# Attention 1: the bf16 high part of the split row maxima is written by ScalarE instead of VectorE

## The chip, the cores and the metric

The program runs on all 8 cores of one Trainium2 chip. Each core holds 8 of the 64 sequences and its own copy of the weights; the cores don't exchange data. The metric is the device time of the slowest core in microseconds, median over repeated executions. Engines are named as in the profile: PE (TensorE), DVE (VectorE), ACT (ScalarE), POOL (GpSimd) and SP (SyncE), which here issues most DMAs. An engine works through its own instructions strictly in program order and meets the others only at semaphores, so an instruction that waits holds up everything behind it on its engine.

## The reference

A sequence is 16 image tokens (16x16 patches of a 64x64 image through a linear layer) and 128 text tokens of width 256. Two blocks follow, each added to its input. The change is inside the softmax of the first one:

```
h = concat(patch_embed(x), txt)                          # 64 x 144 x 256
h = h + attn(layernorm(h))
h = h + ffn(layernorm(h))

def attn(x):                                             # 16 heads of width 16
    qkv = (x @ qkv_w.T + qkv_b).reshape(b, n, 16, 48)
    q, k, v = split(qkv, 3, axis=-1)
    a = softmax(q @ k.T * 16 ** -0.5, axis=-1)
    return (a @ v) @ fc_w.T + fc_b + x

def ffn(x):                                              # second attention, then 8 + 1 experts
    x = x + attention_rope_latent(rmsnorm(x))
    return x + shared_expert(rmsnorm(x)) + top2_of_8_experts(rmsnorm(x))
```

## The kernel before

The program has three stages in a row: embedding and attention 1 (until about 181 us of the profiled execution), attention 2 (until about 348 us) and the experts. The code of the stages is in "parts" (`A` is attention 1, `B` attention 2, `M` the experts), whose functions issue a few instructions on one engine each. The order on every engine is written out by hand at the end of the program, one loop over the sequences `s` for each engine (PE from L1847, DVE from L1987, ACT from L2110, POOL from L2232). Within one turn of the loops, PE computes scores and weighted values of sequence s while other parts already work on s+1, s+2 and s+3: `u = s + 2` is the sequence whose queries and keys are projected, `m = s + 3` the one whose layer norm is computed. When these run past the last sequence, parts of attention 2 for its first sequences stand in their place; on ACT at s = 6 these are `rope_raw`, `square` and `nope_high` of B.

Attention 1 handles a sequence in 4 groups of 4 heads. PE works on bf16 pieces, so that a float32 value is a sum of bf16 parts. The softmax needs the negated maximum of each score row, and the kernel feeds it into a second score product (transposed, keys on the partitions) as extra rows of the stacked operand `a_stacks`. The path of such a maximum, in two halves of two head groups each, is:

1. `scores` (PE, L339 and L343): score rows of group g in PSUM.
2. `maxima` (DVE, L446 and L448): negated row maxima of group g, `a_nmax` and `a_nmax_rem`.
3. `split_max` (DVE) for a half: L457 writes the second plane of `a_nmax` from the remainder rows, L461 casts both planes to bf16 (the high part), and L463 subtracts the high part from the float32 value and writes the low part. All are 128 partitions by 8 or 16 elements.
4. `turn_max` (PE, L356 and L357): turns both parts onto rows of PSUM.
5. `max_rows` (ACT, L538): copies these rows to bf16 (`a_nt`).
6. `spread_max` (DVE, L472, once per group): writes them into the operand `a_stacks`.
7. `scores_t` (PE, L372 and L376), `exps` (ACT, L545 and L546), `weigh` (PE, L386 and L388), `out_even` (ACT, L478) and `out_odd` (DVE, L486).

PE can't start the transposed scores of a half before step 6 is done for it. The first half (groups 0 and 1) is split between `maxima(1)` and `maxima(2)` on DVE, while PE issues `scores(2)`, the second part of the projection of sequence u (`project_qk`, L309) and `scores(3)`, then `turn_max`. The second half is split after `maxima(3)`; PE issues `scores_t(0)`, `scores_t(1)` and `fc` of the sequence before (L401) and then `turn_max`. At s = 6, DVE has `nope_low` (L980) and `v_out` (L1005) of attention 2 between `maxima(2)` and `spread_max(0)`; `nope_low` waits for `nope_high` of ACT (L1073, L1076), and PE projects the values of attention 2 (L827) once `nope_low` has written its part, before `scores_t(0)`. The DMA waits of SP in this stage come from `stack`: it writes the parts of Q and K to DRAM and reads them back stacked; its instructions are not moved.

## Time and profile before

| what | value |
|---|---|
| median of 3 runs | 453.53 us (451.66 to 454.42) |
| the profiled execution, its own time | 454.89 us |
| span of its slowest core (core 4) | 453.0 us |
| spans of the 8 cores | 441.5 to 453.0 us |
| mean granted TensorE clock, by core | 0.931 to 0.962 of full speed |
| attention 1, from its first score product to its last | about 41 to 181 us |

How to read it: the span runs from the first to the last instruction of a core in one profiled execution; the execution's own time is 1.9 us longer than the span of the slowest core. Instruction times are of core 4. A start is in us from the start of the span, the number behind it is the duration in us. In rows of the timeline, a bracket gives the idle time of the engine before the instruction and what ended it. The granted clock of 1.00 is 2.4 GHz, and of 0.50 it is 1.2 GHz.

### The profile page before, as it was taken

Reading aid. Unit: us, or ns where it says so; the run is one execution under the profiler, and the core shown is the slowest. Engines: PE = TensorE matmul, PEld = TensorE weight load, DVE = VectorE, ACT = ScalarE, POOL = GpSimd, SP = SyncE. Lnnn points to the kernel's source line nnn. Section 1 sums busy time; section 2 is a strip of 40 time slices with the busy share of each in tenths; the row PEclk is TensorE's granted clock in tenths of the full one; section 3 lists DMA queues with packets and bytes.
Section 4 is the critical chain, followed back from the end, with each engine's and each line's share of the span. In section 5 each row is a group of like instructions: output and inputs, shape, how many; then the busy total and the mean of one; then the engine's idle time right before and its main releaser. Section 6 shows DMA issues by size and latency. Waiting matters only on the chain.

```text
span 453.0 us, 10014 instructions; the slowest of 8 cores (441.5 to 453.0 us)
## 1 busy us (share of the span) xinstructions
PE 396.9 (88%) x3808; PEld 316.6 (70%) x3808; DVE 247.1 (55%) x687; ACT 226.7 (50%) x513; POOL 158.6 (35%) x182
## 2 busy tenths in 40 slices
PE   4195599999989859899999999999799999999997
PEld 3083365666667525878778777878578888898886
DVE  5143557887777592737557474836363443544323
ACT  1033446755664524666667685766735453343221
POOL 3136324544333330515252432324342533343221
PEclk9677879999989865999999999999999999999999
DMA  7938761364344102033523334131200000000101
GB/s 166 236 121 195 141 119 51 85 119 84 73 82 102 32 22 58 21 89 105 141 73 111 80 98 99 56 93 41 67 1 1 2 0 1 35 1 0 37 0 36
DMA packets 26495, 32.56 MB, mean 72 GB/s; under 512 B 6268, under 2 KB 19740, under 8 KB 26448
## 3 DMA queue, kind: packets, MB, share of 16 engines
q1 hardware_dynamic: 25296, 31.07, 28.4%
q0 software_dynamic: 1152, 0.85, 1.3%
q8 instruction: 31, 0.51, 0.5%
q14 instruction: 16, 0.13, 0.1%
HBM read 18.54 MB, written 4.72 MB: 51 GB/s over the span
## 4 chain that ended last, share of the span: by engine, by line
PE 48%; DVE 18%; issue 11%; ACT 10%; DMA 6%; POOL 5%; SPq 2%; DVEq 0%; POOLq 0%; ACTq 0%
PE psum L1369 11%; PE psum L1394 6%; PE psum L937 3%; PE psum L386 3%; DMA a_spill<-a_part 3%; DVE a_nmax L446 3%; PE psum L388 3%; DMA h<-in_txt 2%; PE psum L401 2%; POOL b_roped_lo L1161 2%; PE psum L827 2%; ACT b_stack_b L1100 2%; PE psum L1379 2%; PE psum L372 2%; DVE m_up L1412 1%
## 5 line engine op out<-in xcount | busy, mean ns | idle before, releaser
L1369 PE MATMUL psum<-m_xn,m_up 128*128 128x384 f32 x324 | 61.6, 339 | 0.0
L1369 PEld LDWEIGHTS psum<-m_xn,m_up 128*128 128x128 f32 x324 | 56.2, 188 | 1.1 <-issue 0.8
L1564 POOL TENSOR_TENSOR m_hidden<-m_hidden,m_hidden 128x384 fp32r<-128x384 f32 x26 | 26.4, 1015 | 65.2 <-ACT m_hidden L1543 65.2
L1543 ACT ACTIVATE m_hidden<-m_hidden 128x384 fp32r<-128x384 f32 x26 | 13.7, 526 | 53.1 <-PE psum L1394 42.1
L1477 DVE TENSOR_TENSOR m_gated<-psum,m_silu 128x384 f32<-128x384 f32 x23 | 12.8, 558 | 44.3 <-PE psum L1369 28.6
L1155 POOL TENSOR_TENSOR b_with_cos<-b_raw,b_rope_cos 128x720 f32<-128x720 f32 x8 | 13.7, 1713 | 63.0 <-ACT b_raw L1082 63.0
L1394 PE MATMUL psum<-m_hidden,m_down 128*128 128x384 f32 x156 | 33.6, 352 | 0.0
L1394 PEld LDWEIGHTS psum<-m_hidden,m_down 128*128 128x128 f32 x156 | 26.0, 188 | 4.2 <-issue 4.0
L446 DVE TENSOR_REDUCE a_nmax<-psum 128x4 f32<-128x576 f32 x32 | 24.0, 752 | 6.5 <-PE psum L343 6.2
L545 ACT ACTIVATE a_prob<-psum 128x576 f32<-128x576 f32 x32 | 20.9, 652 | 11.3 <-PE psum L376 10.9
L1172 POOL TENSOR_TENSOR b_ot<-b_ouz,b_rz 128x576 f32<-128x576 f32 x8 | 14.8, 1844 | 24.4 <-ACT b_rz L1133 24.4
L309 PE MATMUL psum<-a_xn,a_wqk 128*128 128x144 f32 x128 | 21.8, 323 | 1.4 <-DVE a_xn L416 1.4
L1116 ACT ACTIVATE b_prob<-psum 128x512 f32<-128x512 f32 x32 | 18.9, 590 | 7.4 <-PE psum L885 7.4
L1010 DVE TENSOR_REDUCE b_nmax<-psum 128x4 f32<-128x512 f32 x32 | 21.1, 680 | 2.1 <-PE psum L845 2.1
L372 PE MATMUL psum<-a_stacks 128*128 128x144 bf16 x128 | 15.0, 246 | 7.3 <-DVE a_stacks L472 6.6
L339 PE MATMUL psum<-a_stacks 96*128 96x144 bf16 x128 | 15.1, 247 | 7.1 <-DMA a_stacks<-a_spill 3.7
L587 POOL TENSOR_TENSOR a_rest<-a_qk,a_part 128x288 f32<-128x288 f32 x16 | 11.7, 734 | 26.3 <-ACT a_part L525 26.2
L309 PEld LDWEIGHTS psum<-a_xn,a_wqk 128*128 128x128 f32 x128 | 19.3, 217 | 2.2 <-DVE a_xn L416 1.7
L818 PE MATMUL psum<-b_xr,b_wq_rope 128*128 128x144 f32 x128 | 18.5, 299 | 2.1 <-DVE b_xr L972 2.1
L386 PE MATMUL psum<-a_probrem,a_vrem 128*128 128x144 f32 x64 | 20.1, 403 | 0.1
L818 PEld LDWEIGHTS psum<-b_xr,b_wq_rope 128*128 128x128 f32 x128 | 16.9, 197 | 3.6 <-DVE b_xr L972 3.2
L1100 ACT ACTIVATE b_stack_b<-b_stacks 128x512 bf16<-128x512 f32 x32 | 18.2, 617 | 1.7 <-DMA b_stacks<-b_roped_lo 1.7
(247 smaller groups left out, 1027.4 us busy)
## 6 DMA issues: line engine op xcount, KB each, us to landing
a_stacks<-a_spill SPq DMA_DIRECT2D x64, 72.0 KB, 3.5
b_stacks<-b_nope SPq DMA_DIRECT2D x64, 72.0 KB, 2.1
a_spill<-a_part SPq DMA_DIRECT2D x24, 144.0 KB, 2.9
a_stacks<-a_spill SPq DMA_DIRECT2D x16, 144.0 KB, 3.5
b_stacks<-b_roped_hi SPq DMA_DIRECT2D x32, 72.0 KB, 2.1
b_stacks<-b_roped_lo SPq DMA_DIRECT2D x32, 72.0 KB, 2.1
m_raw_up<-in_up SPq DMA_DIRECT2D x4, 512.0 KB, 3.9
m_raw_down<-in_down SPq DMA_DIRECT2D x4, 256.0 KB, 4.0
```

The source lines that it names most:

```text
L309: mm = pe.matmul(ps[:, 4 + which, t * T:(t + 1) * T], wqk[:, k, 2 * which + t, :], xn[n % STAGES][:, k, :], start=(k == 0), stop=(k == DT ...
L372: pe.matmul(b[:, j // 2, (j % 2) * T:(j % 2 + 1) * T], stacked(s, 1, h, 0, P), stacked(s, 0, h, 0, T), start=True, stop=True)
L386: pe.matmul(b, v_place(p, g), prob_rem[g % 2][:], start=True, stop=False)
L446: dve.tensor_reduce(nmax[:, 0, HPG * g:HPG * g + HPG].rearrange("p (b j) -> p b j", b=2), two_heads(b).rearrange("p b (j k) -> p b j k", j ...
L545: act.activation(prob[g % 2][:].rearrange("p (b j) q -> p b (j q)", b=2), two_heads(b), ACT.Exp, scale=HD1 ** -0.5)
L818: mm = pe.matmul(ps[:, 4 + g // 3, (g % 3) * T:(g % 3 + 1) * T], w, xr[:, k, :], start=(k == 0), stop=(k == DT - 1))
L1010: dve.tensor_reduce(nmax[:, HPG * G:HPG * G + HPG], ps[:, G % 2, :].rearrange("p (m k) -> p m k", m=HPG), AX.X, ALU.max, negate=True).then ...
L1100: act.activation(stack_b[:, own, :], places(p)[:, own, 0:P].bitcast(F32), ACT.Copy).then_inc(sem["cast"], 1)
L1116: act.activation(prob_of(s, G)[:], ps[:, 4 + G % 2, :].rearrange("p (m q) -> p m q", m=HPG), ACT.Exp, scale=0.125).then_inc(sem["exp"], 1)
L1369: mm = pe.matmul(gu[b][w][:, 0:width], up_parts[a][:, i, k, w, :], xn_parts[p][x][:, k, :], start=(j == 0 and k == 0), stop=(j == 2 and k ...
L1394: mm = pe.matmul(y[t][:, 0:width], down_parts[a][:, i, t * P:(t + 1) * P], hidden_parts[b][x][:], start=(i == 0 and j == 0), stop=(i == AL ...
L1564: pool.tensor_tensor(hidden_parts[b][1][:], hidden[b][:], hidden_parts[b][0][:].bitcast(F32), ALU.subtract).then_inc(sem["lo"], 1)
```

## The change

The cast L461 leaves `split_max` of DVE and becomes a part of ACT's own, `high_max`, with the same input, output, shape and semaphore (`nm2`). It is a ScalarE Copy, a function that the neighbouring instructions use too. ACT gets it directly ahead of `max_rows` of the same half, 16 times in the program. DVE keeps its wait on `nm2` ahead of the subtraction, which was a wait for its own instruction and is now a wait for ACT. `high_max` waits for `nm1` (L457 done) and, as L461 did, for `nmt` (the turn of the half before).

```diff
--- before
+++ after
@@ split_max (dve)
         dve.tensor_tensor(nmax[:, 1, own].rearrange("p (g j) -> p g j", j=HPG), spread(nmax_rem[:, g], 2, HPG),
                           spread(quadrant[:], 1, n), ALU.mult).then_inc(sem["nm1"], 1)
-        dve.wait_ge(sem["nm1"], done + 1)
-        need(dve, sem["nmt"], done)
-        dve.tensor_copy(nmax_parts[:, :, 0, own], nmax[:, :, own]).then_inc(sem["nm2"], 1)
         dve.wait_ge(sem["nm2"], done + 1)
         dve.tensor_tensor(nmax_parts[:, :, 1, own], nmax[:, :, own], nmax_parts[:, :, 0, own],
                           ALU.subtract).then_inc(sem["nm3"], 1)
@@ new part
+    def high_max(act, s, half):
+
+        done, own = PAIRS * s + half, slice(half * HEADS // 2, (half + 1) * HEADS // 2)
+        act.wait_ge(sem["nm1"], done + 1)
+        need(act, sem["nmt"], done)
+        act.activation(nmax_parts[:, :, 0, own], nmax[:, :, own], ACT.Copy).then_inc(sem["nm2"], 1)
@@ ACT's order
                         B.rope_raw(act, 0)
                         B.square(act, 1)
                         B.nope_high(act, 0)
+                    A.high_max(act, s, 0)
                     A.max_rows(act, s, 0)
...
                     A.exps(act, s, 0)
                     A.exps(act, s, 1)
+                    A.high_max(act, s, 1)
                     A.max_rows(act, s, 1)
```

ACT's instructions of sequence 2 before, from the projection outputs of the sequence u (L517) to `max_rows` of the second half (L538):

```order
L517 ACTIVATE a_qk<-psum,a_bqk 128x144 x2
L538 ACTIVATE a_nt<-psum 32x144
L508 ACTIVATE a_ln_var<-psum,eps 128x144
L510 ACTIVATE a_rstd<-a_ln_var 128x144
L525 ACTIVATE a_part<-a_qk 128x288
L545 ACTIVATE a_prob<-psum 128x576
L546 ACTIVATE a_probrem<-psum 128x144
L545 ACTIVATE a_prob<-psum 128x576
L546 ACTIVATE a_probrem<-psum 128x144
L538 ACTIVATE a_nt<-psum 32x144
```

The same stretch of ACT now; the new instruction is L535, and the lines behind it have other numbers (L514 was L517, L542 was L538, L549 and L550 were L545 and L546):

```order
L514 ACTIVATE a_qk<-psum,a_bqk 128x144 x2
L535 ACTIVATE a_nmax_parts<-a_nmax 128x2x8
L542 ACTIVATE a_nt<-psum 32x144
L505 ACTIVATE a_ln_var<-psum,eps 128x144
L507 ACTIVATE a_rstd<-a_ln_var 128x144
L522 ACTIVATE a_part<-a_qk 128x288
L549 ACTIVATE a_prob<-psum 128x576
L550 ACTIVATE a_probrem<-psum 128x144
L549 ACTIVATE a_prob<-psum 128x576
L550 ACTIVATE a_probrem<-psum 128x144
L535 ACTIVATE a_nmax_parts<-a_nmax 128x2x8
L542 ACTIVATE a_nt<-psum 32x144
```

The cast of the first half stands behind the projection outputs, that of the second half behind both exponentials. Nothing else moved. DVE at sequence 6 before, from the maxima of group 1 to the copies of `spread_max`:

```order
L446 TENSOR_REDUCE a_nmax<-psum 128x4
L448 TENSOR_REDUCE a_nmax_rem<-psum 128x1
L457 TENSOR_TENSOR a_nmax<-a_nmax_rem,a_quadrant 128x8
L461 CAST a_nmax_parts<-a_nmax 128x2x8
L463 TENSOR_TENSOR a_nmax_parts<-a_nmax,a_nmax_parts 128x2x8
L446 TENSOR_REDUCE a_nmax<-psum 128x4
L448 TENSOR_REDUCE a_nmax_rem<-psum 128x1
L980 TENSOR_TENSOR b_nope<-psum,b_nope_b 128x288 x2
L1005 COPY b_v<-psum 128x64
L472 COPY a_stacks<-a_nt 32x4x144 x2
```

The same stretch of DVE now (L460 was L463, L984 was L980):

```order
L446 TENSOR_REDUCE a_nmax<-psum 128x4
L448 TENSOR_REDUCE a_nmax_rem<-psum 128x1
L457 TENSOR_TENSOR a_nmax<-a_nmax_rem,a_quadrant 128x8
L460 TENSOR_TENSOR a_nmax_parts<-a_nmax,a_nmax_parts 128x2x8
L446 TENSOR_REDUCE a_nmax<-psum 128x4
L448 TENSOR_REDUCE a_nmax_rem<-psum 128x1
L984 TENSOR_TENSOR b_nope<-psum,b_nope_b 128x288 x2
L1009 COPY b_v<-psum 128x64
L469 COPY a_stacks<-a_nt 32x4x144 x2
```

DVE has one instruction fewer. Everything from L460 on stands behind ACT's cast, which at sequence 6 stands behind L1077 and L1080 (before: L1073 and L1076).

## Rows read from the trace of the kernel before

**Rows 1.** The page: busy time, share of the span and instructions of each engine.

```profile
PE 396.9 (88%) x3808; PEld 316.6 (70%) x3808; DVE 247.1 (55%) x687; ACT 226.7 (50%) x513; POOL 158.6 (35%) x182
```

**Rows 2.** The chain that ended last, in order of time: start, us, what.

```profile
85.81 0.74 DVE a_nmax_parts L461
...
146.78 0.72 ACT b_nope_b L1073 x2
147.53 0.83 DVE b_nope L980 x2
148.40 1.09 PE psum L827 x8
```

**Rows 3.** Groups by line: the two DVE instructions on the high part (busy us, mean ns).

```profile
L461 DVE CAST a_nmax_parts<-a_nmax 128x16 bf16<-128x16 f32 x16 | 7.3, 457 | 0.5
...
L463 DVE TENSOR_TENSOR a_nmax_parts<-a_nmax,a_nmax_parts 128x16 bf16<-128x16 f32 x16 | 6.2, 389 | 0.6
```

**Rows 4.** Groups by line, ACT: its smallest activation.

```profile
L1524 ACT ACTIVATE m_ratio<-m_diff 128x3 f32<-128x3 f32 x3 | 0.6, 204 | 1.0 <-DVE m_diff L1439 0.9
```

**Rows 5.** Timeline of DVE, sequence 2: the split of both halves.

```profile
81.80 0.35 DVE L457 TENSOR_TENSOR a_nmax<-a_nmax_rem,a_quadrant 128x8 f32<-128x8 f32 x1
...
82.39 0.71 DVE L463 TENSOR_TENSOR a_nmax_parts<-a_nmax,a_nmax_parts 128x16 bf16<-128x16 f32 x1
83.03 0.74 DVE L446 TENSOR_REDUCE a_nmax<-psum 128x4 f32<-128x576 f32 x1
...
84.02 0.53 DVE L472 COPY a_stacks<-a_nt 32x576 bf16<-32x576 bf16 x2
...
85.81 0.73 DVE L461 CAST a_nmax_parts<-a_nmax 128x16 bf16<-128x16 f32 x1
86.58 0.17 DVE L463 TENSOR_TENSOR a_nmax_parts<-a_nmax,a_nmax_parts 128x16 bf16<-128x16 f32 x1
```

**Rows 6.** Timeline of ACT, sequence 2: ahead of each max_rows.

```profile
82.39 0.65 ACT L517 ACTIVATE a_qk<-psum,a_bqk 128x144 f32<-128x144 f32 x2
...
86.28 0.31 ACT L546 ACTIVATE a_probrem<-psum 128x144 f32<-128x144 f32 x1
```

**Rows 7.** Timeline of POOL, sequence 2: the instruction beside the second cast.

```profile
85.71 0.80 POOL L416 TENSOR_TENSOR a_xn<-a_xc,a_rstd 128x288 f32<-128x288 f32 x1
```

**Rows 8.** Timeline of PE: turn_max of sequence 2, second half, and fc of sequence 3.

```profile
86.81 0.23 PE L356 MATMUL psum<-ident,a_nmax_parts 128*32 128x128 bf16 x1
...
100.02 1.90 PE L401 MATMUL psum<-a_ot,a_fcw 128*128 128x144 f32 x8
```

**Rows 9.** Timeline of DVE and ACT, sequence 6, first half.

```profile
146.74 0.29 DVE L448 TENSOR_REDUCE a_nmax_rem<-psum 128x1 f32<-128x144 f32 x1
...
147.53 0.68 ACT L1076 ACTIVATE b_nope<-b_nope_b 128x576 fp32r<-128x576 bf16 x1
```

**Rows 10.** Timeline of ACT, DVE and POOL, sequence 0.

```profile
49.79 0.63 ACT L517 ACTIVATE a_qk<-psum,a_bqk 128x144 f32<-128x144 f32 x2
...
50.77 0.53 DVE L472 COPY a_stacks<-a_nt 32x576 bf16<-32x576 bf16 x2 [2.94 <-ACT a_nt L538]
...
53.35 0.78 POOL L581 TENSOR_TENSOR a_res<-h,a_xn 128x288 f32<-128x288 f32 x1
```

**Rows 11.** Timeline of ACT and DVE, sequence 5, first half.

```profile
127.52 0.63 ACT L517 ACTIVATE a_qk<-psum,a_bqk 128x144 f32<-128x144 f32 x2
...
127.74 0.75 DVE L446 TENSOR_REDUCE a_nmax<-psum 128x4 f32<-128x576 f32 x1
```

**Rows 12.** Timeline of POOL and DVE, sequence 7, first half.

```profile
165.94 1.54 POOL L1161 TENSOR_TENSOR b_roped_lo<-b_roped,b_roped_b 128x720 fp32r<-128x720 f32 x1
...
166.04 1.48 DVE L461 CAST a_nmax_parts<-a_nmax 128x16 bf16<-128x16 f32 x1
```

**Rows 13.** Timeline of DVE: spread_max of sequences 3 and 4, first half.

```profile
98.60 0.53 DVE L472 COPY a_stacks<-a_nt 32x576 bf16<-32x576 bf16 x2
...
114.46 0.53 DVE L472 COPY a_stacks<-a_nt 32x576 bf16<-32x576 bf16 x2
```

More of the change, by code:

```diff
@@ L629, in attention1 @@
         out_even, out_odd, sums, residual, max_rows, inv_std)
-    stage.square = square
+    stage.square, stage.high_max = square, high_max
     stage.copy_keys_rem, stage.spread_max = copy_keys_rem, spread_max
```

## The prediction

> **What bounds the kernel now.** I read the page's busy shares first, then the chain that ended last, then the timelines of the engines around each cast. The busy shares say that VectorE is not short of time: DVE 55%, ACT 50%, PE 88% of the span [rows 1]. So moving work off VectorE is worth nothing as such; what counts is who waits for the moved instruction. The chain shows that there is something to wait for: the cast L461 stands on it with 0.74 us in sequence 2, as it does in most second halves, and at sequence 6 the chain runs ScalarE L1073, VectorE L980, TensorE L827 [rows 2]. Attention 1 is a ring of short steps PE, DVE, ACT; a step that slips moves all that follows. The only DMAs waited for in this stage hang on ScalarE's and GpSimd's instructions of the same ring, so they slip along with it.
>
> How long the cast itself takes: 16 casts were busy 7.3 us, 457 ns each on the mean [rows 3], but in the second half of sequence 2 one ran from 85.81 to 86.54 beside a GpSimd instruction that ran from 85.71 to 86.51 [rows 5, 7], while the subtraction after it, of the same shape, took 0.17 us [rows 5]. So an undisturbed one is 0.17 us and the rest is waiting until GpSimd is through. The subtraction is exposed in the same way: 0.71 us at 82.39 against 0.17 us at 86.58 [rows 5]. The Trainium skill ("SBUF — State Buffer", section on the two separate sides) says that VectorE and GpSimd share a port pair as an exclusive lock, and that VectorE instructions with two SBUF inputs take part too. By that, taking the cast away doesn't end the exposure, since the subtraction stays; the sum by the rule is the same as by the rows.
>
> **The change part by part.** It removes 16 casts from DVE, adds 16 activations to ACT and turns DVE's wait for itself into a wait for ACT. No DMA, no matmul and nothing of GpSimd is moved.
>
> *Price of the activation.* The trace of before has no 128x16 activation. The smallest is 128x3 with 204 ns [rows 4]; from above the second exponential, 128x144, bounds it with 0.31 us [rows 6]. I take 0.20. The handoff between two engines I take as 0.04 us, which is about what lies between the subtraction's end (86.75) and TensorE's turn at 86.81 [rows 5, 8]. By the Trainium skill ("ScalarE: Activation LUTs", section on what ACT_TABLE_LOAD costs) 16 elements would cost 199 ns, and back-to-back activations overlap by 93 ns; by that the sum would be 4.45 us instead of 4.75.
>
> *First half, sequences 1 to 4.* ACT is in the middle of L517, which ends at 83.04 (82.39 + 0.65) [rows 6], while L457 is done at 82.15 (81.80 + 0.35) [rows 5]. The cast can start at about 83.07, ends at 83.27, and the subtraction runs 83.31 to 83.48 (GpSimd is free by then, so 0.17 instead of 0.71). Behind it on DVE waits `maxima(2)`, L446, which started at 83.03, 0.07 before the subtraction's end, and now starts at 83.41: 0.38 late without overlap on ACT, 0.28 with it. I take 0.30. Behind L446 come L448 and `spread_max`, L472 at 84.02 [rows 5], for which TensorE waits with idle hands before the transposed scores. So 0.30 us each, four times: 1.2 us. The same pattern repeats in each of these sequences.
>
> *Second half, sequences 1 to 4.* ACT ends both exponentials at 86.59 (86.28 + 0.31) [rows 6], 0.05 after the old cast's end at 86.54. Cast to 86.82, subtraction 86.86 to 87.03 instead of 86.58 to 86.75: 0.28 late, 0.18 with overlap; I take 0.20. TensorE's turn L356 started 0.06 after the subtraction [rows 5, 8], so it has no slack, and `weigh` stands behind it. In sequence 3 `fc` ran at the low clock for 1.90 us until 101.92 [rows 8] and hides it. Three times 0.20: 0.6 us. What covers the other sequences' second halves (5, 6 and 7) is the same late `fc`; without that cover they cost 0.2 each.
>
> *Sequence 0.* ACT's L517 ends only at 50.42 (49.79 + 0.63) and DVE's L472 starts at 50.77 [rows 10]. Cast to 50.65, subtraction to 50.86, L446 from 50.79, and 0.99 us later (83.03 to 84.02 [rows 5]) L472 at 51.78: 1.0 us late. Part comes back in the second half: there the old subtraction waited for GpSimd's L581 until 54.13 (53.35 + 0.78) [rows 10], and L581 itself moves only with ACT, about 0.7. I take 0.7 (from 0.65 to 1.0).
>
> *Sequence 5.* L517 ends at 128.15, cast to 128.38, subtraction from 128.42, L446 from 128.52 instead of 127.74 [rows 11]: 0.78, with overlap 0.68. I take 0.7.
>
> *Sequence 6, the largest term.* The cast stands on ACT behind `nope_high`, whose last instruction L1076 ends at 148.21 (147.53 + 0.68) [rows 9]; the old cast, subtraction and L446 were through to L448 at 146.74. Cast 148.24 to 148.44, subtraction from 148.48, L446 from 148.58, L448 0.67 later at 149.25, ended at 149.54. Only then comes L980, which started at 147.53 and for which TensorE waited with L827 at 148.40 [rows 2]: it starts at about 149.5. That is 1.95 us, straight on the chain.
>
> *Sequence 7, a gain.* The old cast met GpSimd's L1161 and took 1.48 us, to 167.52 [rows 12], and the subtraction came after it. ACT is free before that; the subtraction then takes the wait for L1161 and ends when the old cast did: one subtraction less, 0.4 us (0.39 mean [rows 3]).
>
> Sum: 1.2 + 0.6 + 0.7 + 0.7 + 1.95 - 0.4 = 4.75 us. On the profiled execution this makes the span 453.0 + 4.75 = 457.8 and its own time 454.89 + 4.75 = 459.6; on the median of the runs, 453.53, it makes 458.3. Bounds of the unknown costs: where the cast starts 0.1 us before its neighbour's end and takes no more than VectorE's own 0.17 us, the ten late places give 4.1; without any overlap and with 0.31 us per activation 6.8. A gain is excluded by the order on ACT, save for the case below.
>
> The Trainium skill ("Perfetto Trace Analysis", "Optimizing Scalar/DVE Operations") advises to move work from VectorE to ScalarE when VectorE is saturated; at 55% it is not, so the rule speaks against a gain, as the rows do.
>
> **The rivals.**
> - *Low clock.* TensorE's idle time in front of the transposed scores grows. The granted clock already falls in places: `fc` of sequence 3 took 1.90 us, and the period from one first `spread_max` to the next was 15.86 us from sequence 3 to 4, against 14.58 from 2 to 3 [rows 5, 13]. One such stretch costs 1.3 us. More idle time may bring one to three of them: 459.6 to 462.2. Against it: the slot 2 to 3 has the same idle time as 3 to 4 and didn't fall.
> - *Relief of VectorE, the one that ends not slower.* The place is the second half. If ACT took the cast when L457 is done instead of behind the exponentials, the subtraction would start about 0.5 us sooner than the old one, since the wait for GpSimd is gone. Four such gains (sequences 0, 1, 2, 4) are 2.1 us; with the 0.4 of sequence 7 against the 1.95 of sequence 6 that is -0.55 us, 453.0. It decides where the exponentials end: they would have to be through by about 86.0. They ended at 86.59 [rows 6], and ACT's order is fixed.
> - *Sequence 6 is hidden.* If TensorE or ScalarE had slack behind L980, the 1.95 us would vanish: 4.75 - 1.95 = 2.8 us, 456.3. Against it: L980 and L827 are on the chain itself [rows 2].
> - *The change doesn't do what it says*, because ScalarE's Copy needed another table: the neighbours on ACT include Copies and exponentials without a load between them, so this I leave at nothing.
>
> **How the numbers follow.** A measurement of this kernel tells about 1% from no change, so 4.5 us; slower begins at 458.07, right beside the forecast. Forecast 45%, a little over half of it above that bound (25%); low clock 28%, all slower; sequence 6 hidden 15% and relief 12%, both within 1% but for 3% that I leave to a true gain. That gives slower 53%, same 44%, faster 3%. The forecast's own range is 4.1 to 6.8 us, 457.6 to 460.3. The range goes down into the case of sequence 6 hidden, to 455.0, and up to the low clock's end, 462.0.
>
> **What would show it.** On the profile after: a 128x16 activation of about 0.20 us; the first-half `maxima(2)` waiting for ScalarE on DVE, about 0.3 to 0.4 us later behind L517's end; the subtraction at 0.17 us in first halves of sequences 1 to 4; the period of an undisturbed sequence 15.1 us instead of 14.58; at sequence 6 a gap of over 3 us on DVE ahead of the subtraction, and L980 (now L984) almost 2 us behind the end of L1077 rather than right after it; DVE busy down by some 7 us. I am wrong if the period stays at 14.6, if TensorE's L827 isn't late, or if the time is below 455.

## The result and the profile after

The changed kernel takes 458.77 us (median of 6 runs, 457.33 to 460.65) against 452.89 us of the kernel before (6 runs on the same chip, 451.31 to 455.10). The ratio is 1.0135, 95% interval 1.0103 to 1.0168: slower by about 6 us. Some executions had the cores of one die at a lower granted clock and took up to 7% longer; ratios, intervals, mean spans and low-clock times in this text leave these out, while the medians in us include them, so a ratio is not the quotient of the two medians beside it. A second measurement on another chip, told below as e13, gave 1.0139 (1.0098 to 1.018). The profiled execution took 458.36 us; its slowest core, core 6, spans 456.6 us. The instruction times below are of core 6 unless another is named, so differences between instructions are compared with before, not their starts.

The page of the profile after, its busy shares:

```profile
PE 399.4 (87%) x3808; PEld 319.4 (70%) x3808; DVE 237.5 (52%) x671; ACT 228.9 (50%) x529; POOL 158.7 (35%) x182
```

Against [rows 1], VectorE has 9.6 us less to do, ScalarE 2.2 us more, and the program is longer. That is the first thing to see: a busy sum that falls says nothing as long as its engine wasn't the bound.

The groups by line show where the time went (busy us, mean ns of one, then the idle time just before them and what ended it):

```profile
L535 ACT ACTIVATE a_nmax_parts<-a_nmax 128x16 bf16<-128x16 f32 x16 | 3.5, 219 | 0.4 <-DVE a_nmax L457 0.4
L460 DVE TENSOR_TENSOR a_nmax_parts<-a_nmax,a_nmax_parts 128x16 bf16<-128x16 f32 x16 | 3.7, 234 | 20.0 <-ACT a_nmax_parts L535 20.0
L356 PE MATMUL psum<-ident,a_nmax_parts 128*32 128x128 bf16 x16 | 4.1, 259 | 9.3 <-DVE a_nmax_parts L460 9.3
```

The activation costs 219 ns, and only 0.4 us in all was spent waiting for VectorE, at one of the 16 places: at the other 15 the input was there when ScalarE came to the cast. VectorE in turn stood idle 20.0 us ahead of the 16 subtractions, where it had stood 0.6 us before [rows 3], and TensorE 9.3 us ahead of the turn, where it had stood 5.6 us before. So the wait isn't made of the cast. It is made of what stands ahead of the cast on ScalarE.

The timeline of VectorE in sequence 2 after the change:

```profile
82.97 0.35 DVE L457 TENSOR_TENSOR a_nmax<-a_nmax_rem,a_quadrant 128x8 f32<-128x8 f32 x1
84.34 0.17 DVE L460 TENSOR_TENSOR a_nmax_parts<-a_nmax,a_nmax_parts 128x16 bf16<-128x16 f32 x1 [1.03 <-ACT a_nmax_parts L535]
84.44 0.75 DVE L446 TENSOR_REDUCE a_nmax<-psum 128x4 f32<-128x576 f32 x1
...
85.43 0.53 DVE L469 COPY a_stacks<-a_nt 32x576 bf16<-32x576 bf16 x2
...
87.00 0.19 DVE L457 TENSOR_TENSOR a_nmax<-a_nmax_rem,a_quadrant 128x8 f32<-128x8 f32 x1
88.14 0.17 DVE L460 TENSOR_TENSOR a_nmax_parts<-a_nmax,a_nmax_parts 128x16 bf16<-128x16 f32 x1 [0.95 <-ACT a_nmax_parts L535]
```

The timeline of ScalarE beside it:

```profile
83.55 0.65 ACT L514 ACTIVATE a_qk<-psum,a_bqk 128x144 f32<-128x144 f32 x2
84.09 0.22 ACT L535 ACTIVATE a_nmax_parts<-a_nmax 128x16 bf16<-128x16 f32 x1
...
87.69 0.31 ACT L550 ACTIVATE a_probrem<-psum 128x144 f32<-128x144 f32 x1
87.86 0.24 ACT L535 ACTIVATE a_nmax_parts<-a_nmax 128x16 bf16<-128x16 f32 x1
```

And TensorE, which waits behind both:

```profile
84.57 0.23 PE L356 MATMUL psum<-ident,a_nmax_parts 128*32 128x128 bf16 x1 [0.63 <-DVE a_nmax_parts L460]
...
85.79 0.42 PE L372 MATMUL psum<-a_stacks 128*128 128x144 bf16 x4 [0.54 <-DVE a_stacks L469]
...
86.86 1.25 PE L401 MATMUL psum<-a_ot,a_fcw 128*128 128x144 f32 x8
88.37 0.23 PE L356 MATMUL psum<-ident,a_nmax_parts 128*32 128x128 bf16 x1 [0.26 <-DVE a_nmax_parts L460]
```

In the first half L457 is through at 83.32, but ScalarE is busy with the projection outputs until 84.20; the cast starts 0.11 us before their end and the subtraction 0.03 us after its own release. In the second half both exponentials stand ahead (until 88.00), and TensorE, through with `fc` (L401) at 88.11, idles 0.26 us. The same waits of TensorE before, in the same sequence:

```profile
83.16 0.23 PE L356 MATMUL psum<-ident,a_nmax_parts 128*32 128x128 bf16 x1 [0.38 <-DVE a_nmax_parts L463]
...
84.38 0.42 PE L372 MATMUL psum<-a_stacks 128*128 128x144 bf16 x4 [0.54 <-DVE a_stacks L472]
```

So the wait that grew in the first half is the one ahead of the turn (L356), from 0.38 to 0.63 us. The one ahead of the transposed scores (L372) stayed at 0.54 us: both ends of it moved back together. Ahead of the second turn it was 0.12 us before [rows 8] and is 0.26 us now.

The subtraction itself has become short, 0.17 instead of 0.71 us in the first half [rows 5]: by the time ScalarE lets it run, GpSimd is done.

The large single wait is at sequence 6. VectorE first, then ScalarE, then TensorE:

```profile
147.38 0.17 DVE L457 TENSOR_TENSOR a_nmax<-a_nmax_rem,a_quadrant 128x8 f32<-128x8 f32 x1
150.89 0.17 DVE L460 TENSOR_TENSOR a_nmax_parts<-a_nmax,a_nmax_parts 128x16 bf16<-128x16 f32 x1 [3.33 <-ACT a_nmax_parts L535]
150.98 0.75 DVE L446 TENSOR_REDUCE a_nmax<-psum 128x4 f32<-128x576 f32 x1
...
151.86 0.81 DVE L984 TENSOR_TENSOR b_nope<-psum,b_nope_b 128x288 fp32r<-128x288 f32 x2
```

```profile
149.32 0.71 ACT L1077 ACTIVATE b_nope_b<-psum 128x288 bf16<-128x288 f32 x2 [1.98 <-PE psum L804]
150.07 0.68 ACT L1080 ACTIVATE b_nope<-b_nope_b 128x576 fp32r<-128x576 bf16 x1
150.66 0.20 ACT L535 ACTIVATE a_nmax_parts<-a_nmax 128x16 bf16<-128x16 f32 x1
```

```profile
152.72 1.59 PE L831 MATMUL psum<-b_wkva,b_xr 128*128 128x32 f32 x8 [0.93 <-DVE b_nope L984]
```

L984 begins 1.83 us behind the end of L1077 (150.03); before, the same pair was 0.03 us apart (147.50 to 147.53) [rows 2]. The chain that ended last now passes through the cast at this place (start, us, what):

```profile
149.32 0.72 ACT b_nope_b L1077 x2
...
150.66 0.21 ACT a_nmax_parts L535
...
150.89 0.17 DVE a_nmax_parts L460
151.06 0.67 DVE a_nmax L446
151.73 0.21 DVE a_nmax_rem L448
151.94 0.74 DVE b_nope L984 x2
152.68 0.04 issue
152.72 1.60 PE psum L831 x8
```

Sequence 7, the one place where the change gains:

```profile
170.61 0.80 DVE L457 TENSOR_TENSOR a_nmax<-a_nmax_rem,a_quadrant 128x8 f32<-128x8 f32 x1
172.18 0.74 DVE L460 TENSOR_TENSOR a_nmax_parts<-a_nmax,a_nmax_parts 128x16 bf16<-128x16 f32 x1 [0.77 <-ACT a_nmax_parts L535]
172.84 0.74 DVE L446 TENSOR_REDUCE a_nmax<-psum 128x4 f32<-128x576 f32 x1
```

From L457 to the next L446 it is 2.23 us, against 2.65 us before: 0.42 us less.

A clean measure of all this is the period from the first `spread_max` of a sequence to that of the next, on all 8 cores. Where the granted clock is full, it repeats within 0.03 us:

| interval | before | after | difference |
|---|---|---|---|
| sequences 1 to 2, 2 to 3, 3 to 4, each | 14.58 | 14.98 | 0.40 |
| 4 to 5 | 14.28 | 15.07 | 0.79 |
| 5 to 6 | 19.82 | 21.70 | 1.88 |

The 21.70 us have 0.5 us of low clock in them, as no core of this profile had a full clock there; in e6, told below, one had, with 21.65 us.

But not all periods are undisturbed. The windows of two neighbouring periods of the profile after (us, busy time and instructions of each engine, then the granted clock, DMA share and GB/s):

```profile
85.43:100.41 14.98, 13.54 (x156) 9.38 (x156) 10.36 (x37) 9.53 (x29) 6.80 (x10) 1.00 0.32 81
100.41:116.57 16.16, 15.00 (x156) 10.52 (x156) 10.35 (x36) 9.52 (x29) 6.79 (x10) 0.89 0.60 98
```

The second has the same matmuls as the first, at a granted clock of 0.89 on the mean, and is 1.18 us longer. Its `fc` shows why: 2.24 us at the low level where an undisturbed one takes 1.25.

```profile
101.83 2.24 PE L401 MATMUL psum<-a_ot,a_fcw 128*128 128x144 f32 x8
```

Before, 5 of the 32 periods from sequence 1 to 5 (four on each of 8 cores) were such long ones; after, 15 of 32.

### The profile page after: what moved, and what is told of

The parts are those of the page before. It is cut to its first block, busy times and chain, and to the rows that moved or that the text cites. A ratio compares the mean times of both kernels' runs of the same rounds, so it can differ in the third digit from the quotient of the medians.

```text
span 456.6 us, 10014 instructions; the slowest of 8 cores (449.5 to 456.6 us)
## 1 busy us (share of the span) xinstructions
PE 399.4 (87%) x3808; PEld 319.4 (70%) x3808; DVE 237.5 (52%) x671; ACT 228.9 (50%) x529; POOL 158.7 (35%) x182
## 4 chain that ended last, share of the span: by engine, by line
PE 56%; DVE 13%; ACT 11%; issue 9%; POOL 4%; DMA 4%; SPq 2%; DVEq 0%; ACTq 0%; POOLq 0%
PE psum L1373 11%; PE psum L1398 6%; PE psum L941 3%; PE psum L386 3%; PE psum L401 3%; PE psum L388 2%; DMA a_spill<-a_part 2%; PE psum L309 2%; PE psum L372 2%; PE psum L831 2%; DMA h<-in_txt 2%; POOL b_roped_lo L1165 2%; PE psum L1383 2%; PE psum L804 1%; ACT b_stack_b L1104 1%
## 5 line engine op out<-in xcount | busy, mean ns | idle before, releaser
L446 DVE TENSOR_REDUCE a_nmax<-psum 128x4 f32<-128x576 f32 x32 | 24.1, 752 | 6.8 <-PE psum L343 6.4
L549 ACT ACTIVATE a_prob<-psum 128x576 f32<-128x576 f32 x32 | 20.9, 652 | 12.3 <-PE psum L376 11.8
L372 PE MATMUL psum<-a_stacks 128*128 128x144 bf16 x128 | 15.6, 254 | 4.5 <-DVE a_stacks L469 3.6
L386 PE MATMUL psum<-a_probrem,a_vrem 128*128 128x144 f32 x64 | 18.9, 382 | 0.4 <-ACT a_probrem L550 0.4
L884 PE MATMUL psum<-b_stacks,b_roped_hi 128*128 128x512 f32 x32 | 19.2, 600 | 0.0
```

The lines of the kernel that those rows point to most:

```text
L372: pe.matmul(b[:, j // 2, (j % 2) * T:(j % 2 + 1) * T], stacked(s, 1, h, 0, P), stacked(s, 0, h, 0, T), start=True, stop=True)
L386: pe.matmul(b, v_place(p, g), prob_rem[g % 2][:], start=True, stop=False)
L446: dve.tensor_reduce(nmax[:, 0, HPG * g:HPG * g + HPG].rearrange("p (b j) -> p b j", b=2), two_heads(b).rearrange("p b (j k) -> p b j k", j ...
L549: act.activation(prob[g % 2][:].rearrange("p (b j) q -> p b (j q)", b=2), two_heads(b), ACT.Exp, scale=HD1 ** -0.5)
L884: pe.matmul(b, roped_hi[p][:, GROUPS, 0:P], q, start=False, stop=False)
```

## The experiments

Three numbers are told of each run: the ratio to the kernel before on the same chip, the undisturbed periods, and, for most, what became of the mean span of a core (over its 8 cores), which is steadier than the slowest core's. The standard error of a difference of two mean spans is 0.2 to 0.5 us, that of a difference in low-clock time 1 to 2 us. Low-clock time is worked out from each run's list as 2 x (1 - mean granted clock) x span, since the lower level is half of the upper. For the changed kernel, measured again as e13, it is 52.1 us a core against 41.7 before.

### Sequence 6 alone, and all but it (e1, e2)

In e1 the cast goes to ScalarE at sequence 6, first half, and stays on VectorE everywhere else; e2 is the reverse (`return s == seqs - 2 and half == 0`).

```diff
--- after
+++ e1
+    def by_dve(s, half):
+        return not (s == seqs - 2 and half == 0)
@@ split_max (dve)
+        if by_dve(s, half):
+            dve.wait_ge(sem["nm1"], done + 1)
+            need(dve, sem["nmt"], done)
+            dve.tensor_copy(nmax_parts[:, :, 0, own], nmax[:, :, own]).then_inc(sem["nm2"], 1)
         dve.wait_ge(sem["nm2"], done + 1)
@@ high_max (act)
+        if by_dve(s, half):
+            return
```

> Only the first-half cast of sequence 6 is on ScalarE, the other 15 are VectorE's. Theory (queue position): the cast stands behind nope_high and moves VectorE's L980 and TensorE's L827 about 2 us back, all of it on the chain: +1.9 to +2.1 us on the kernel before, ratio 1.0045. Rival (the step is hidden by slack behind it): below +0.5 us, ratio 1.001 or less. Rival (low clock is most of the loss): +0.5 to +3, with more low-clock stretches right behind sequence 6.

> All casts but the first-half one of sequence 6 are on ScalarE. Theory: the changed kernel's loss of about 6.1 us less the 2 us of sequence 6: +4 us, ratio 1.009, periods of 14.98 us in sequences 1 to 4 as in the changed kernel. Rival (sequence 6 hidden): the whole loss stays, ratio 1.0135. Rival (the steady sequences cost little and the clock the rest): the same ratio, but with the number of long periods (16.1 us instead of 14.98) that the changed kernel has.

e1 took 457.95 us against 452.58, ratio 1.0106 (1.006 to 1.0152). VectorE on core 4 of e1:

```profile
141.55 0.17 DVE L461 TENSOR_TENSOR a_nmax<-a_nmax_rem,a_quadrant 128x8 f32<-128x8 f32 x1
145.06 0.17 DVE L468 TENSOR_TENSOR a_nmax_parts<-a_nmax,a_nmax_parts 128x16 bf16<-128x16 f32 x1 [3.34 <-ACT a_nmax_parts L545]
```

The wait is the one of the changed kernel, 3.34 us, and the period from 5 to 6 goes from 19.82 to 21.71, while the others stay at 14.58 and 14.28. So one cast of 0.2 us costs 1.89 us by its place. The mean span rose by 3.4 us, not by 1.9, and low-clock time from 41.4 to 47.7 us: the rest came with it. In the profiled executions 0.8 us of it stand in the period behind, from 6 to 7 (mean over the cores 20.0 us against 19.2), with 12.7 us of low clock in it against 9.4.

e2 took 459.30 us against 452.58, ratio 1.0174 (1.0131 to 1.0216), where 1.009 was expected. Its periods are those of the changed kernel (14.98, 15.08), and the one from 5 to 6 is 19.87 where undisturbed. Yet the mean span rose by 6.0 us, nearly as much as with sequence 6. In the profiled execution 7 of 8 cores had over 6 us of low clock between sequences 5 and 6, and periods of 22.15 to 24.03 us in place of 19.87. The changed kernel has low clock there too, but less: 4.4 us on the mean of its cores (5.9 in e13) against 7.3 in e2 and 2.1 before. So the mean period there is 22.55 us against 22.99 (23.44 in e13): of the 1.9 us saved, 1.0 to 1.5 us were given back at the same place.

### First halves alone, second halves alone (e3, e4)

The same edit with `by_dve` returning `half == 1` (e3: ScalarE casts all first halves) and `half == 0` (e4: all second halves).

> First-half casts on ScalarE, second-half casts on VectorE. Theory: four steady sequences at 0.3 us, 0.7 to 1.0 in sequence 0, 0.7 in 5, 2.0 in 6, minus 0.4 in 7, so +4.2 to +4.5 us and a period of 14.87 us, ratio 1.0095 without further low-clock stretches, 1.012 with them. Rival (second halves carry the loss, as they wait behind both exponentials): +1 us or less.

> Second-half casts on ScalarE, first-half casts on VectorE. Theory: 0.1 to 0.2 us in each of sequences 1, 2 and 4 and nothing elsewhere, period 14.7 us, +0.3 to +0.8 us, ratio 1.0015. Rival (relief of VectorE pays where GpSimd had held up the cast): no change or up to 1 us faster. Rival (idle time of TensorE lowers the clock even for so little): over +1.5 us with more long periods.

e3 took 459.30 us against 452.58, ratio 1.0156 (1.0123 to 1.0189), mean span 6.8 us above before; periods 14.83 and 14.93. First halves thus cost 0.25 us in sequences 2 to 4 and 0.65 in sequence 5. e4 took 453.98 us, ratio 1.0029 (1.0003 to 1.0055), mean span 1.1 us above before; periods 14.73 and 14.43, so a second half costs 0.15 us. The two add up to what the changed kernel shows: 0.25 + 0.15 = 0.40, and 0.65 + 0.15 = 0.80. A second half of e4 in the timeline of VectorE, core 0:

```profile
83.03 0.20 DVE L461 TENSOR_TENSOR a_nmax<-a_nmax_rem,a_quadrant 128x8 f32<-128x8 f32 x1
84.17 0.18 DVE L468 TENSOR_TENSOR a_nmax_parts<-a_nmax,a_nmax_parts 128x16 bf16<-128x16 f32 x1 [0.94 <-ACT a_nmax_parts L545]
```

Low-clock time rose to 51.0 us in e3 and stayed at 41.9 in e4. Nearly all of the loss is in the first halves (sequence 6 among them), where TensorE's wait ahead of the turn grows from 0.38 to 0.63 us.

### The same cast earlier in ScalarE's queue (e5)

If the place in the queue is the cause, and not the hand-over between engines, the cast on ScalarE should cost nothing when it stands further ahead.

```diff
--- after
+++ e5
                         A.first_part(act, u, 0)
+                        A.high_max(act, s, 0)
                         A.qk_out(act, u, 1)
...
                         B.square(act, 1)
+                        A.high_max(act, s, 0)
                         B.nope_high(act, 0)
-                    A.high_max(act, s, 0)
+                    else:
+                        A.high_max(act, s, 0)
...
                     A.exps(act, s, 0)
-                    A.exps(act, s, 1)
                     A.high_max(act, s, 1)
+                    A.exps(act, s, 1)
```

> As the changed kernel, but ScalarE takes each cast earlier: in first halves ahead of the second projection output (at sequence 6 ahead of nope_high), in second halves between the two exponentials. Theory (place in ScalarE's queue is the cause of the waits): the steady period falls from 14.98 us back to 14.4 to 14.6 and sequence 6 loses its 1.9 us, so about the time of before, ratio 0.998 to 1.002. Rival (handing the value over and back costs by itself): the period stays above 14.8 us, ratio above 1.005. Rival (relief of VectorE): under 14.3 us, ratio below 0.995.

It took 453.28 us against 452.46, ratio 1.0004 (0.9981 to 1.0028). The periods are 14.40 (0.18 less than before), 14.73 from 4 to 5 (0.45 more) and 19.87. Three gains of 0.18 and one loss of 0.45 make about nothing, as measured (mean span 0.3 us below before), and low-clock time stayed (42.6 against 42.8 us). The loss is at sequence 5: before, TensorE hadn't waited there for the first turn; now it waits 0.71 us, as the cast stands behind `first_part`, and the subtraction behind it takes 0.70 instead of 0.18 us. So the loss of the changed kernel hangs on the order of ScalarE, not on the hand-over to another engine.

Why the gain is only 0.18 us shows in the second half, core 4, first VectorE, then GpSimd:

```profile
79.19 0.19 DVE L457 TENSOR_TENSOR a_nmax<-a_nmax_rem,a_quadrant 128x8 f32<-128x8 f32 x1
79.67 0.48 DVE L460 TENSOR_TENSOR a_nmax_parts<-a_nmax,a_nmax_parts 128x16 bf16<-128x16 f32 x1 [0.28 <-ACT a_nmax_parts L535]
```

```profile
79.32 0.80 POOL L416 TENSOR_TENSOR a_xn<-a_xc,a_rstd 128x288 f32<-128x288 f32 x1
```

The subtraction is released at 79.67 and runs until 80.15, 0.03 us behind the end of GpSimd's L416 at 80.12: it has inherited the cast's wait for GpSimd. This is the exposure that [rows 5, 7] show for the cast. The rule that the prediction weighed (the Trainium skill, "SBUF — State Buffer", the section on the two separate sides: VectorE and GpSimd exclude each other) agrees with the row: the exposure passed to the next instruction of VectorE.

### One place moved (e12)

The changed kernel with only `high_max(s, 0)` of sequence 6 ahead of `nope_high`.

```diff
--- after
+++ e12
                         B.square(act, 1)
+                        A.high_max(act, s, 0)
                         B.nope_high(act, 0)
-                    A.high_max(act, s, 0)
+                    if n != last:
+                        A.high_max(act, s, 0)
```

> The changed kernel with one edit: at sequence 6 ScalarE takes the first-half cast ahead of nope_high instead of behind it. Theory (waits add up one by one): the interval from spread_max of sequence 5 to that of 6 falls from 21.70 to 19.9 us where the clock is full, and the mean span over the cores by about 2 us against the changed kernel (451.7). Rival (as the run with all casts but this one suggests): the wait goes, but more low-clock time comes in its place, and the mean span stays above 453 us.

458.84 us against 453.54, ratio 1.0124 (1.0092 to 1.0156). The undisturbed period from 5 to 6 is 19.85 to 19.88 again, so the wait of 1.9 us is gone. The mean span was 5.0 us above before, against 6.4 for the changed kernel in e13: 1.4 us came back, with a standard error of 0.6 us, and low-clock time, at 52.7 us, was as much as in e13. Six of 8 cores had over 3 us of low clock in that period, 4.3 us on the mean of all, which isn't more than in the changed kernel. The mean period there, 21.22 us, is 1.8 to 2.2 us below the changed kernel's. So here, other than in e2, the wait came back in full at its place, and the mean span can't tell 1.4 from 1.9 us.

### TensorE kept busy in its waits (e6, e7)

In e6 (on the changed kernel) and e7 (on the one before) TensorE issues 4 more matmuls at its wait ahead of the first transposed scores and 2 more ahead of the second turn, into banks that are overwritten afterwards. They add work whose result isn't used.

```diff
@@ turn_max (pe)
+        if half == 1:
+            pe.wait_ge(sem["max"], GROUPS * s + 4)
+            low = slice(0, SPLIT * HD1)
+            for j in range(2):
+                pe.matmul(st_banks(2)[:, 0, j * T:(j + 1) * T], stacked(s, 1, 8 + j, 0, P)[low],
+                          stacked(s, 0, 8 + j, 0, T)[low], start=True, stop=True)
         pe.wait_ge(sem["nm3"], PAIRS * s + half + 1)
@@ scores_t (pe)
+        if g == 0:
+            need(pe, sem["qk"], 2 * projected)
+            low = slice(0, SPLIT * HD1)
+            for j in heads:
+                pe.matmul(st_banks(0)[:, j // 2, (j % 2) * T:(j % 2 + 1) * T], stacked(s, 1, j, 0, P)[low],
+                          stacked(s, 0, j, 0, T)[low], start=True, stop=True)
         pe.wait_ge(sem["rows"], GROUPS * s + g + 1)
         if g == 0:
-            need(pe, sem["qk"], 2 * projected)
+            pass
```

> The changed kernel with 4 more 128x144 matmuls (results overwritten) on TensorE ahead of its wait for the first transposed scores, and 2 ahead of its wait for the second turn, in each sequence. Theory (some 2 us of the loss are low-clock stretches that TensorE's longer idle times bring): fewer periods of 16.1 us, a mean granted clock above 0.95 instead of 0.945, and 1 to 2.5 us faster than the changed kernel, ratio 1.009. Rival (the clock falls for the work done, not for idle time): clock lower and time the same or longer, ratio 1.0135 or more.

> The kernel before with the same 6 more matmuls in each sequence. Theory: low-clock stretches of sequences 1 to 4 go, 0 to 1.5 us faster than before, ratio 0.998. Rival: the filler is itself on the path or lowers the clock, ratio 1.002 or more.

The undisturbed periods didn't change (14.98 in e6, 14.58 in e7), so the added matmuls delay nothing there. The long periods between sequences 1 and 5 went: 1 of 32 in e6, 0 of 32 in e7, where the kernels without filler had 15 and 8 (the two profiles of the changed one) and 5. The filler takes up about half of those two waits: in e6 the first is 0.29 us instead of 0.54, the second 0.13 instead of 0.26. The wait ahead of the first turn, which the change made longer, has no filler and is 0.63 us as before. All that differs is how long TensorE is idle, 1.06 instead of 1.43 us in an undisturbed period of e6 and 0.67 instead of 1.03 in e7, so its idle time belongs to what brings these falls of the clock.

The total didn't follow. e6 took 459.79 us against 452.46, ratio 1.0183 (1.0143 to 1.0223) where 1.009 was expected, its mean span 7.9 us above before; e7 454.60 us, ratio 1.0057 (1.0034 to 1.0079), mean span 0.15 us above before. Low-clock time rose by 7.2 us in e6 and fell by 3.9 in e7, so the rival of e7, that the filler lowers the clock, isn't what happened. On some cores the rest of the program is longer. A stretch of attention 2 on core 6 of e6, and ScalarE in it:

```profile
227.86:245.44 17.58, 15.93 (x203) 13.18 (x202) 8.26 (x22) 9.62 (x22) 4.89 (x5) 1.00 0.44 115
```

```profile
240.96 1.15 ACT L1116 ACTIVATE b_stack_b<-b_stacks 128x512 bf16<-128x512 f32 x2 [1.64 <-DMA b_stacks<-b_roped_lo]
```

The corresponding stretch on core 0, of the same execution:

```profile
226.93:242.96 16.03, 15.31 (x199) 12.93 (x199) 8.45 (x24) 9.67 (x22) 4.89 (x5) 1.00 0.48 126
```

```profile
238.46 1.13 ACT L1116 ACTIVATE b_stack_b<-b_stacks 128x512 bf16<-128x512 f32 x2
```

Core 6 needs 1.6 us more at a granted clock shown as 1.00, so it isn't the clock. It is a wait for a DMA: ScalarE stands 1.64 us ahead of L1116 for the transfers that bring `b_roped_lo` back into `b_stacks`, and core 0 doesn't wait there. From issue to landing these take 2.1 us (median of core 6), the longest 3.9 us. A sequence of attention 2 takes 20.6 us undisturbed; 22.1 us or more stand 6 times in the profile of e6 and 5 times in that of e7 among the first four of each core, always with this wait, and in no other profile is one of them above 21.6 us. Why the transfer lands late is open, as the filler isn't in this stage.

The profiled executions show how the two make up the total. From sequence 1 to 6, e7 is 1.4 us shorter than before on the mean of the cores, and behind sequence 7 it is 1.4 us longer. e6 is 2.2 to 2.7 us shorter than the changed kernel from 1 to 6 and 2.1 us longer behind 7. So the filler does in attention 1 what was expected of it, and it is no way to get the time back.

### The path shortened instead (e8, e10, e11)

These three leave out the low part of the negated maxima, so the scores are shifted by a rounded maximum; a shift common to a whole row cancels in the softmax. e8 (on the kernel before) drops the subtraction and lets the cast release the turn. e10 (on the kernel before) also lets L457 write bf16 straight into the operand, so that only 8 elements are left to cast and nothing waits for anything. e11 has the same two instructions, the cast on ScalarE at e5's early places and the other on VectorE, side by side.

```diff
--- before
+++ e10
+        need(dve, sem["nmt"], done)
+        dve.tensor_copy(nmax_parts[:, 0, 0, own], nmax[:, 0, own]).then_inc(sem["nm1"], 1)
-        dve.tensor_tensor(nmax[:, 1, own].rearrange("p (g j) -> p g j", j=HPG), spread(nmax_rem[:, g], 2, HPG),
-                          spread(quadrant[:], 1, n), ALU.mult).then_inc(sem["nm1"], 1)
-        dve.wait_ge(sem["nm1"], done + 1)
-        need(dve, sem["nmt"], done)
-        dve.tensor_copy(nmax_parts[:, :, 0, own], nmax[:, :, own]).then_inc(sem["nm2"], 1)
-        dve.wait_ge(sem["nm2"], done + 1)
-        dve.tensor_tensor(nmax_parts[:, :, 1, own], nmax[:, :, own], nmax_parts[:, :, 0, own],
-                          ALU.subtract).then_inc(sem["nm3"], 1)
+        dve.tensor_tensor(nmax_parts[:, 1, 0, own].rearrange("p (g j) -> p g j", j=HPG), spread(nmax_rem[:, g], 2, HPG),
+                          spread(quadrant[:], 1, n), ALU.mult).then_inc(sem["nm3"], 1)
```

> The kernel before without the subtraction L463: the low part of the maxima stays zero, so the shift inside the softmax is the bf16 value of the maximum, which cancels between numerator and denominator. It takes one VectorE step off the path that the change lengthened. Theory (each half waits for the last of VectorE's small instructions): in first halves maxima(2) comes about 0.6 us sooner (the subtraction had met GpSimd there), in second halves turn_max 0.2 us sooner: period 13.9 to 14.2 us, 4 to 6 us faster in all, ratio 0.989. Rival (TensorE or ScalarE has other work due there): period 14.4 or more, under 1.5 us.

> The kernel before without the low part, and with L457 writing its plane in bf16 directly, so that the cast covers 8 instead of 16 elements and neither waits for the other. Theory: as without the low part, less one wait between two VectorE instructions: period 13.6 to 13.9 us, 5.5 to 8 us faster than before, ratio 0.985. Rival (the cast's wait for GpSimd in second halves decides): period 13.87 as without the low part.

> No low part; L457 writes its plane in bf16 on VectorE, while ScalarE casts the other plane, early in its queue (first half between first_part and the second projection output, ahead of nope_high at sequence 6; second half between the exponentials). Neither waits for the other, only TensorE for both. Theory: the move to ScalarE pays once nothing on VectorE waits for it and the cast's wait for GpSimd (0.74 us in second halves) is gone: period 13.1 to 13.5 us, 8 to 11 us faster than before, ratio 0.98. Rival (TensorE has no gap left in second halves): period 13.8 and 5.5 to 6.5 us, ratio 0.987.

e8: 446.32 us against 452.46, ratio 0.9875 (0.9845 to 0.9904), periods 13.87 and 13.99, mean span 5.8 us below before. e10: 447.45 us against 453.54, ratio 0.9842 (0.9806 to 0.9878), periods 13.76 and 13.86, mean span 8.1 us below before. e11: 447.89 us, ratio 0.9878 (0.9845 to 0.9912), periods 13.76 and 13.95, mean span 5.7 us below. For e11 a period of 13.1 to 13.5 us had been expected; its rival came. e10 is faster than both kernels.

None of the three had a long period between sequences 1 and 5 (0 of 32 each); TensorE is idle for 0.45 to 0.49 us in each of their undisturbed periods, where it was 1.03 us before. Low-clock time fell in e10 from 43.0 to 35.8 us. Its VectorE, then its TensorE, core 0:

```profile
82.27 0.33 DVE L458 CAST a_nmax_parts<-a_nmax 128x8 bf16<-128x8 f32 x1
82.51 0.15 DVE L459 TENSOR_TENSOR a_nmax_parts<-a_nmax_rem,a_quadrant 128x8 bf16<-128x8 f32 x1
```

```profile
81.06 0.42 PE L372 MATMUL psum<-a_stacks 128*128 128x144 bf16 x4 [0.45 <-DVE a_stacks L468]
...
82.13 1.25 PE L401 MATMUL psum<-a_ot,a_fcw 128*128 128x144 f32 x8
83.30 0.23 PE L356 MATMUL psum<-ident,a_nmax_parts 128*32 128x128 bf16 x1
```

The second half's split is over at 82.66, while `fc` runs until 83.38, so the turn waits for nothing. That is why e11 can't be better here: whatever its two instructions save side by side, nobody waits for the split any more. The one gap left is 0.45 us ahead of the first transposed scores, which is the turn, `max_rows` and `spread_max`.

### The changed kernel once more (e13)

> The changed kernel itself once more, beside the kernel before on one chip, since spans of all cores of the kernel before are not listed with its first result. Theory (waits of 4.4 us, the rest low-clock time): mean span over the cores +6 us, some 8 us more low-clock time per core, ratio 1.0135. Rival (the reordering at sequence 6 did gain, and only the chip was slower in that run): mean span +7 us or more here against the +5.0 of the reordered kernel.

458.80 us against 451.89 on another chip, ratio 1.0139 (1.0098 to 1.018). The undisturbed periods are again 14.97 and 15.06 to 15.09; 8 of 32 were long. The mean span is 6.4 us above before, low-clock time 10.4 us. The first profile of the changed kernel, e2, e12 and this run, which have the same periods from 1 to 5 and 1.43 us of idle time of TensorE in each, had 15, 6, 9 and 8 long ones of 32, so one profile's count is loose.

## Why the prediction was right, and where it wasn't

The forecast was 458.3 us, slower; the changed kernel took 458.77 us. The mechanism, a cast that is late because of what stands ahead of it on ScalarE, is what e1 to e5 show: with the cast at the same engine and another place (e5) the loss is gone. But the 6 us are made up otherwise than the sum had it.

- *Price of the activation*: 0.20 us taken, 219 ns measured on the mean (198 to 238 on core 6). In the rows of sequence 2 it starts 0.11 and 0.14 us before its neighbour's end, at sequence 6 0.09 us before it. The estimate of 199 ns worked out from the Trainium skill ("ScalarE: Activation LUTs", section on what ACT_TABLE_LOAD costs) agrees with the shortest of the 16, not with their mean; its overlap of 93 ns agrees with the start at sequence 6, the other two are larger. Hand-over: 0.04 taken, 0.03 measured (84.31 to 84.34).
- *First halves, sequences 1 to 4*: 0.30 each forecast; e3 measured 0.25 in sequences 2 to 4; taken for sequence 1 too, it is 1.00 in all, instead of 1.2. The path through `spread_max` that the prediction priced moved as it said, but the idle time of TensorE didn't grow "in front of the transposed scores", as the prediction had it: it grew ahead of the turn, 0.38 to 0.63 us.
- *Second halves*: 0.20 each for three; e4 measured 0.15, in all of sequences 1 to 4. In sequence 5 it is 0.04 (the period from 5 to 6 is 19.86 to 19.88 us in e4). That `fc` at the low clock hides one was right for the core looked at, but on a core with a full clock there is no such cover. Four times 0.15 is 0.60, by chance the 0.6 forecast.
- *Sequence 0*: 0.7 forecast. From the start of the last projection output to the second `spread_max` it was 5.05 to 5.10 us before and 5.84 to 5.86 after on the cores that the low clock touches least: about 0.76. The first half is 0.89 late (0.98 to 1.87), and 0.13 of it came back.
- *Sequence 5*: 0.7 forecast, 0.65 by e3.
- *Sequence 6*: 1.95 forecast, 1.88 to 1.89 by the changed kernel and e1. It was straight on the chain, as [rows 2] showed.
- *Sequence 7*: -0.4 forecast, -0.42 measured.

Together the waits are 1.00 + 0.60 + 0.76 + 0.65 + 1.88 - 0.42 = 4.47 us, where the sum had 4.75.

The step that failed is "Low clock", which stood among the rivals with a chance of 28% instead of in the sum. It came in on top of the waits: 15 and 8 long periods of 32 against 5, low-clock time up by 10.4 us a core in e13, and a mean span 6.4 us longer, of which 4.5 are the waits and 1.9 are left. The profiles bear this out in part: from sequence 1 to 6 the mean of the cores lies 3.5 us above the undisturbed periods after (2.9 in e13) and 1.6 us before, so 1.9 (1.3) us of clock were added there. What low clock costs elsewhere wasn't separated. I had a reason against it, that two slots with the same idle time differed; but equal periods of one core fall in one place and not in another, and one core's profile can't tell how often. The count over 8 cores could have. That the forecast of the time is near is luck in part: 0.3 us too much in the waits stood against this missing 1.9 us, and the kernel before measured 0.6 us less this time (452.89 against the 453.53 that the forecast started from). The step itself is 5.9 us here and 6.9 in e13, against 4.75 forecast.

Of the other rivals: sequence 6 wasn't hidden as such, its wait stands fully in the period. Taking it away returned 0.4 us of mean span in e2 and 1.4 in e12, each with a standard error of 0.6 us. In e2 the clock took most of it back; in e12 that isn't shown. Relief of VectorE didn't come in the changed kernel, and e5 shows why it would have been small: freed of the cast, the subtraction waits for GpSimd. The prediction had supposed 0.5 us a place there; 0.18 a period was measured. And ScalarE needed no table load for the cast: there are 6 a core in the profile before and in the one after.

Of what was to be seen, the undisturbed period was to be 15.1 us; it is 14.98. VectorE's busy time was to fall by 7 us; it fell by 9.6, since the subtractions, too, no longer met GpSimd in most places (234 ns in place of 389 [rows 3]). That gain on an engine with time to spare was worth nothing.

## What to carry to other kernels

Before an operation is moved to another engine, write down what stands ahead of it there at each of its places and when that ends: here a cast of 0.2 us cost 0.25 us behind a projection output and 1.9 us behind another stage's 1.4 us of work, and nothing in the sum when it was put a step further ahead. Price a new wait of TensorE with what the clock takes on top, counted over all cores, and don't count on a removed wait to come back whole: in e2 most of it didn't. And where a chain of small operations is waited for, look first for an operation that it can do without: leaving out the subtraction brought 1.25% (e8) where moving the cast brought nothing at the best places that were tried (e5).

## What the runs showed of the hardware

- In the periods between sequences 1 and 5 the granted clock was either full throughout or at its lower level for a part of it (0.89 on the mean in the window shown), and this cost 1.1 to 1.3 us of the period, in e5 up to 1.5. In the period from 5 to 6 it was low for up to about 10 us, with periods up to 24.77 instead of 21.70 us after and 24.03 instead of 19.87 in e2. The same program on the same chip has them on some cores and not on others.
- A little more idle time of TensorE inside a stage that is otherwise full has a price of its own, and it doesn't add up: the mean span rose by 3.4 us in e1 and 6.0 in e2, 9.4 together, against 6.4 with both changes (e13). Low-clock time a core rose by 6.3 us with sequence 6 alone (e1), by 10.6 with all but it (e2), by 10.4 with both (e13), by 9.6 with the first halves, sequence 6 among them (e3), and by 0.5 with the second halves (e4), with standard errors of 1 to 2 us. That idle time of TensorE has a part in it is shown for sequences 1 to 5 by the filler, and by e8, e10 and e11, where it is halved and no period was long; what decides between the places is not settled.
- With filler in attention 1, some cores needed 1.6 us or more on top of 20.6 us for a sequence of attention 2 at a full granted clock, while ScalarE waited for a transfer (1.64 us in the one shown). Why it lands late is open.
- A VectorE instruction of 0.17 us beside one of GpSimd ended 0.03 us after it, whichever instruction it was: the cast before, the subtraction in e5.
